# Attention: maxima of a pair of heads in one of two double banks, scores in a ring of three single banks, 64-row products

### What is the reference?

```python
G = H // Hkv                                     # 4 query heads per key head
Q = apply_rope((X @ Wq).reshape(Bs, Ts, H, dh))  # 2 x 1024 x 32 x 16
K = apply_rope((X @ Wk).reshape(Bs, Ts, Hkv, dh))
V = (X @ Wv).reshape(Bs, Ts, Hkv, dh)
scores = jnp.einsum('bkgtd,bksd->bkgts', Qh, Kh) / jnp.sqrt(jnp.float32(dh))
scores = jnp.where(causal[None, None, None], scores, -jnp.inf)
attn = jax.nn.softmax(scores, axis=-1)
out = jnp.einsum('bkgts,bksd->bkgtd', attn, Vh)
return out @ Wo
```

### What was edited?

The maxima of a pair of heads now lie side by side in one double bank, of which there are two, and one reduction of 128 partitions by 1024 columns takes both. The scores get three single banks, used in turn by the four heads of a unit, and each head has an exponential of its own. Products of maxima and scores span 64 rows for each head: the query stack is filled up with zeros, and each load of the query stack first writes zeros into its two rows of shifts, by two more DMA of two rows. The semaphore that counted filled banks is split by kind and by half. The diff below is cut to these parts; the rest adapts counts and slots.

```diff
@@ -448,15 +448,20 @@
     return s
 
 
-def pad_stack(nc, k_stack, padded):
+def pad_stacks(nc, q_stack, k_stack, padded):
 
     for j in range(2):
-        nc.gpsimd.memset(f32(k_stack[TILE * j + TILE // 2:TILE * (j + 1)]), 1.0).then_inc(padded, 1)
-
-
-def load_q_stack(sp, r, stack, b, kv, tc, loaded):
+        rows = slice(TILE * j + TILE // 2, TILE * (j + 1))
+        nc.gpsimd.memset(f32(k_stack[rows]), 1.0).then_inc(padded, 1)
+        nc.gpsimd.memset(f32(q_stack[rows]), 0.0).then_inc(padded, 1)
+
+
+def load_q_stack(sp, r, stack, b, kv, tc, loaded, zero=None):
 
     for j in range(2):
+        if zero is not None:
+            row = TILE * j + SHIFT_ROW
+            sp.dma_start(f32(stack[row:row + 2, :, tc * CH:(tc + 1) * CH]), zero).then_inc(loaded, 16)
         for part, half in enumerate((0, 0, 1)):
             row = TILE * j + DH * part
             sp.dma_start(f32(stack[row:row + DH, :, tc * CH:(tc + 1) * CH]),
...
-    BANKS = 3
+    BANKS = 2
+    SCORES = 3
...
-    PROLOGUE = 2 * NM + 2 * HEAD + 1
+    PROLOGUE = NM + HEAD + 1
     STEP = ring_of(None)[1]
+    assert STEP % BANKS == 0 and 2 * G * NU % SCORES == 0
 
...
-        s_ps = [ctx.enter_context(nc.psum_tensor(f"s_ps{i}", [P, 2, CH], F32)) for i in range(2)]
-        m_ps = [ctx.enter_context(nc.psum_tensor(f"m_ps{i}", [P, CH], F32)) for i in range(BANKS)]
+        s_ps = [ctx.enter_context(nc.psum_tensor(f"s_ps{i}", [P, CH], F32)) for i in range(SCORES)]
+        m_ps = [ctx.enter_context(nc.psum_tensor(f"m_ps{i}", [P, 2, CH], F32)) for i in range(BANKS)]
...
+        def score_bank(u, hp, j):
+            return (G * u + 2 * hp + j) % SCORES
 
...
-                        act.wait_ge(s["scored"], 2 * NU * g + 2 * u + hp + 1)
-                        nc.scalar.activation(probs[u % 3][:, 2 * hp:2 * hp + 2, off:], s_ps[hp][:, :, off:],
-                                             ACT.Exp).then_inc(s["exped"], 1)
+                        for j in range(2):
+                            act.wait_ge(scored[j], 2 * NU * g + 2 * u + hp + 1)
+                            nc.scalar.activation(probs[u % 3][:, 2 * hp + j, off:], s_ps[score_bank(u, hp, j)][:, off:],
+                                                 ACT.Exp).then_inc(s["exped"], 1)
...
-            def max_pair(slot, bank, p):
+            def max_pair(g, bank, p):
                 pair = PAIRS[p]
+                if len(pair) == 2:
+                    out, wide = negmax[:, :, :, :, 0], m_ps[bank][:].rearrange("p j (c h s) -> p j c h s", c=2, h=2)
+                else:
+                    tb, sc, hps, w = pair
+                    out = negmax[:, :, sc, hps[0]:hps[-1] + 1, tb - sc * (CH // P)]
+                    wide = m_ps[bank][:, :, 0:len(hps) * w].rearrange("p j (h s) -> p j h s", h=len(hps))
                 for j in range(2):
-                    src = m_ps[(bank + j) % BANKS]
-                    if len(pair) == 2:
-                        out, wide = negmax[:, :, j, :, 0], src[:].rearrange("p (c h s) -> p c h s", c=2, h=2)
-                    else:
-                        tb, sc, hps, w = pair
-                        out = negmax[:, sc, j, hps[0]:hps[-1] + 1, tb - sc * (CH // P)]
-                        wide = src[:, 0:len(hps) * w].rearrange("p (h s) -> p h s", h=len(hps))
-                    dve.wait_ge(s["filled"], slot + j + 1)
-                    nc.vector.tensor_reduce(out, wide, AX.X, ALU.max, negate=True).then_inc(s["drained"], 1)
+                    dve.wait_ge(maxima[j], NM * g + p + 1)
+                nc.vector.tensor_reduce(out, wide, AX.X, ALU.max, negate=True).then_inc(s["drained"], 1)
 
...
-                        if i == 0 and not (isinstance(slot, int) and slot + j < BANKS):
-                            pe.wait_ge(s["drained"], slot + j - BANKS + 1)
+                        if i + j == 0 and not (isinstance(slot, int) and slot < BANKS):
+                            pe.wait_ge(s["drained"], slot - BANKS + 1)
                         last[j] = nc.tensor.matmul(
-                            m_ps[(bank + j) % BANKS][:, i * w:(i + 1) * w],
-                            qs[par][TILE * j:TILE * j + SHIFT_ROW, hp, tb * P:(tb + 1) * P],
-                            ks[par][TILE * j:TILE * j + SHIFT_ROW, sc * CH:sc * CH + w], start=(i == 0),
+                            m_ps[bank][:, j, i * w:(i + 1) * w],
+                            qs[par][TILE * j:TILE * (j + 1), hp, tb * P:(tb + 1) * P],
+                            ks[par][TILE * j:TILE * (j + 1), sc * CH:sc * CH + w], start=(i == 0),
                             stop=(diag >= CH and i == len(parts) - 1), skip_group_check=True)
                 if diag < CH:
                     for half, mask in enumerate((r.mask_lo, r.mask_hi)):
                         for j in range(2):
                             rows = slice(TILE * j, TILE * (j + 1))
-                            out = m_ps[(bank + j) % BANKS][:, 0:len(parts) * w].rearrange("p (h s) -> p h s", h=masks)
+                            out = m_ps[bank][:, j, 0:len(parts) * w].rearrange("p (h s) -> p h s", h=masks)
                             last[j] = nc.tensor.matmul(out[:, :, diag + TILE * half:diag + P], r.unit_r[rows, half],
                                                        mask[rows, 0:masks], start=False, stop=(half == 1),
                                                        skip_group_check=True)
                 for j in range(2):
-                    last[j].then_inc(s["filled"], 1)
+                    last[j].then_inc(maxima[j], 1)
 
             def scores(g, u, hp, par):
                 tc, sb, off = width(u)
-                if not (isinstance(g, int) and g == 0 and u == 0):
-                    pe.wait_ge(s["exped"], 2 * NU * g + 2 * u + hp - 1)
                 for j in range(2):
-                    rows = slice(TILE * j, TILE * j + ROWS)
-                    last = nc.tensor.matmul(s_ps[hp][:, j, off:], ks[par][rows, sb * P:(sb + 1) * P],
-                                            qs[par][rows, hp, tc * CH + off:(tc + 1) * CH], start=True, stop=True)
-                last.then_inc(s["scored"], 1)
+                    rows = slice(TILE * j, TILE * (j + 1))
+                    n = G * u + 2 * hp + j
+                    if not (isinstance(g, int) and g == 0 and n < SCORES):
+                        pe.wait_ge(s["exped"], G * NU * g + n - SCORES + 1)
+                    nc.tensor.matmul(s_ps[score_bank(u, hp, j)][:, off:], ks[par][rows, sb * P:(sb + 1) * P],
+                                     qs[par][rows, hp, tc * CH + off:(tc + 1) * CH], start=True,
+                                     stop=True).then_inc(scored[j], 1)
 
```

More of the change, by code:

```diff
@@ L366, in rotate @@
                 nc.gpsimd.tensor_tensor(o[:, :, 1], c[:, :, 1], sn[:, :, 0], ALU.add).then_inc(s["rot_done"], 1)
-            pad_stack(nc, r.k_stack0, s["padded"])
-            pool.wait_ge(s["padded"], 2)
+            pad_stacks(nc, r.q_stack0, r.k_stack0, s["padded"])
+            pool.wait_ge(s["padded"], 4)
             add_bias(0)
@@ L435, in step @@
                         sp.wait_ge(stored[i], 32 * TB // 2)
-                    sp.wait_ge(s["padded"], 2)
+                    sp.wait_ge(s["padded"], 4)
                     load_k_stack(sp, r, r.k_stack0, 0, 0, s["stack_in"])
@@ L546, in ring_of @@
                 slots[what] = at
-                at += 2 if what[0] == "pair" else 1
+                at += 1
         return slots, at
-    PROLOGUE = 2 * NM + 2 * HEAD + 1
+    PROLOGUE = NM + HEAD + 1
     STEP = ring_of(None)[1]
+    assert STEP % BANKS == 0 and 2 * G * NU % SCORES == 0
     def ring_start(g):
@@ L557, in ring_start, with ring_bank @@
         return PROLOGUE + ring_of(0)[1] + (g - 1) * STEP
-    def ring_bank(g, par):
-        return (ring_start(g) if isinstance(g, int) else PROLOGUE + ring_of(0)[1] + (par + BANKS - 1) * STEP) % BANKS
+    def ring_bank(g):
+        return (ring_start(g) if isinstance(g, int) else PROLOGUE + ring_of(0)[1]) % BANKS
     with ExitStack() as ctx:
@@ L569, in phase_attention @@
         probs = [sb_(f"probs{i}", [P, G, CH]) for i in range(3)]
+        zero = sb_("zero_rows", [2, 2, CH])
         negmax = sb_("negmax", [P, 2, 2, 2, TB])
@@ L575, in phase_attention @@
         rden = sb_("rden", [P, CH // P, G])
-        s_ps = [ctx.enter_context(nc.psum_tensor(f"s_ps{i}", [P, 2, CH], F32)) for i in range(2)]
-        m_ps = [ctx.enter_context(nc.psum_tensor(f"m_ps{i}", [P, CH], F32)) for i in range(BANKS)]
+        s_ps = [ctx.enter_context(nc.psum_tensor(f"s_ps{i}", [P, CH], F32)) for i in range(SCORES)]
+        m_ps = [ctx.enter_context(nc.psum_tensor(f"m_ps{i}", [P, 2, CH], F32)) for i in range(BANKS)]
         o_ps = ctx.enter_context(nc.psum_tensor("o_ps", [P, CH], F32))
-        s = semaphores(nc, ctx, "a", "padded q0_in0 q0_in1 q0_in2 q1_in0 q1_in1 q1_in2 k_in0 k_in1 k_in2 v_ready filled "
-                 "drained maxed combined shift_hi shift_in0 shift_in1 shift_in2 "
```

(74 more changed lines are left out.)

6 lines of the change are left out of this document (3 added, 3 removed).

### What does the profiler show before the change?

The page is one execution under the profiler, slowest core; times in us unless marked ns, Lnnn a source line. Parts: engine busy times, 40 slices in busy tenths (PEclk is TensorE's granted clock), DMA queues, the critical chain, the costliest instruction groups (busy, mean ns, idle before and its releaser), DMA issues. The chain is left out here.

```text
span 1348.1 us, 23482 instructions
## 1 busy us (share of the span) xinstructions
PE 1174.7 (87%) x7578; PEld 823.9 (61%) x7578; DVE 817.2 (61%) x1411; ACT 553.3 (41%) x830; POOL 432.5 (32%) x540
## 2 busy tenths in 40 slices
PE   3899968999999999999999789779788499999797
PEld 2688845554545545444443267668677388888585
DVE  1566558668685676786785067557532066667476
ACT  1222100556564464564567623242433155555310
POOL 3343310111111111111111232111254477877563
PEclk9899965669695797997899989879999699999898
DMA  9122340011111111111110000030000378998645
GB/s 259 51 79 78 107 136 1 13 37 37 37 38 38 28 41 31 37 38 37 37 38 2 2 25 0 8 128 1 1 1 1 118 233 297 311 315 311 209 132 188
DMA packets 94572, 117.40 MB, mean 87 GB/s; under 512 B 30435, under 2 KB 56163, under 8 KB 94486
## 3 DMA queue, kind: packets, MB, share of 16 engines
q1 hardware_dynamic: 83206, 89.11, 20.6%
q0 software_dynamic: 8544, 24.67, 6.0%
q10 hardware_dynamic: 2736, 2.43, 0.7%
HBM read 80.45 MB, written 35.18 MB: 86 GB/s over the span
## 5 line engine op out<-in xcount | busy, mean ns | idle before, releaser
L707 DVE TENSOR_REDUCE negmax<-m_ps 128x1 f32<-128x512 f32 (+3 forms) x608 | 369.1, 656 | 120.2 <-PE m_ps L813 73.2
L689 ACT ACTIVATE probs<-s_ps 128x1024 f32<-128x1024 f32 (+3 forms) x384 | 289.8, 810 | 283.0 <-PE s_ps L825 282.9
L803 PE MATMUL m_ps<-k_stack,q_stack 48*128 48x512 f32 (+3 forms) x768 | 239.6, 494 | 39.7 <-DVE negmax L707 13.2
L803 PEld LDWEIGHTS m_ps<-k_stack,q_stack 48*128 48x128 f32 x768 | 117.5, 226 | 203.6 <-DVE negmax L707 146.0
L666 POOL TENSOR_SCALAR_AFFINE_SELECT probs<-probs 128x512 f32<-128x512 f32 x128 | 81.2, 634 | 497.3 <-ACT probs L689 497.3
L839 PE MATMUL o_ps<-probs,v_cur 128*32 128x512 f32 (+3 forms) x1536 | 187.9, 566 | 0.8 <-ACT o_sb L676 0.4
L825 PE MATMUL s_ps<-q_stack,k_stack 50*128 50x512 f32 (+3 forms) x768 | 139.0, 417 | 7.2 <-ACT probs L689 6.0
L1474 PE MATMUL bo_ps<-vb,gate 128*128 128x128 f32 x576 | 89.6, 296 | 19.8 <-POOL gate L1251 11.8
L825 PEld LDWEIGHTS s_ps<-q_stack,k_stack 50*128 50x128 f32 x768 | 81.7, 220 | 31.5 <-ACT probs L689 24.3
L1474 PEld LDWEIGHTS bo_ps<-vb,gate 128*128 128x128 f32 x576 | 81.1, 206 | 30.9 <-issue 15.0
L1272 ACT ACTIVATE gate<-bs_ps 128x512 f32<-128x512 f32 (+1 forms) x96 | 46.7, 491 | 111.9 <-PE bs_ps L1460 111.5
(11 more groups left out here) (261 smaller groups left out, 2329.4 us busy)
## 6 DMA issues: line engine op xcount, KB each, us to landing
AN<-in_ew_dram SPq DMA_DIRECT2D x93, 256.0 KB, 4.0
slot_y<-y_out SPq DMA_DIRECT2D x31, 512.0 KB, 6.1
q_stack<-qk_turned SPq DMA_DIRECT2D x192, 64.0 KB, 2.3
k_stack<-qk_turned SPq DMA_DIRECT2D x96, 64.0 KB, 2.3
qk_turned<-qkT_h SPq DMA_DIRECT2D x16, 320.0 KB, 2.6
qk_turned<-qkT_l SPq DMA_DIRECT2D x16, 320.0 KB, 3.1
Y<-in_X_dram SPq DMA_DIRECT2D x4, 1024.0 KB, 12.0
x_rows<-AN SPq DMA_DIRECT2D x1, 4096.0 KB, 13.6
```

The costliest lines, as they stand in the source:

```text
L689: nc.scalar.activation(probs[u % 3][:, 2 * hp:2 * hp + 2, off:], s_ps[hp][:, :, off:], ACT.Exp).then_inc(s["exped"], 1)
L707: nc.vector.tensor_reduce(out, wide, AX.X, ALU.max, negate=True).then_inc(s["drained"], 1)
L803: last[j] = nc.tensor.matmul(m_ps[(bank + j) % BANKS][:, i * w:(i + 1) * w], qs[par][TILE * j:TILE * j + SHIFT_ROW, hp, tb * P:(tb + 1) * ...
```

### What were the times without the change?

| | us |
|---|---|
| time, median of three runs (lowest, highest) | 1353.31 (1350.24, 1359.82) |
| profiled execution: its own time, and its span | 1349.94, 1348.1 |
| TensorE matmuls busy | 1174.7 (87%) |
| VectorE busy | 817.2 (61%) |
| ScalarE busy | 553.3 (41%) |
| first and last product of maxima begin at | 182.8 and 724.8 |
| last exponential begins at | 769.7 |
| L707, all reductions of maxima (608) | 369.1 |
| L707, mean of one of 128x384, from 200 to 700 us | 0.553 |
| L689, all exponentials (384) | 289.8 |
| L689, idle before them for the scores of L825 | 282.9 |
| L803, idle of the weight load before the maxima, for reductions of L707 | 146.0 |
| L825, idle of the weight load before the scores, for exponentials of L689 | 24.3 |
| mean granted clock of TensorE | 0.882 |

### What happened to the run time?

Change in run time: +6.9%.

| | before | after |
|---|---|---|
| median, us (runs; lowest to highest) | 1351.78 (4; 1341.26 to 1359.82) | 1443.49 (4; 1432.32 to 1457.79) |
| profiled execution, its span | 1349.94, 1348.1 | 1432.32, 1430.3 |
| ratio with its 95% interval | | 1.0688 (1.0628 to 1.0748) |
| attention, first product of maxima to last scaling of the output, us | 182.8 to 773.6 | 185.0 to 855.8 |
| all that follows it, us | 574.5 | 574.5 |

The change made the kernel 6.9% slower. The ratio compares fast runs alone; the run of 1457.79 us, with a lower granted clock (0.857 against 0.869 to 0.880), is not in it. In the profiled executions 80 of the 82 us of difference lie in attention and 2 before it, and the opening, up to the first score product, became 7 us shorter.

The account below looks back on a forecast made before the run. Attention was taken as a three-engine loop, VectorE's 46 instructions making about 30 us a step at full clock, with TensorE's speed counting too. 1353 less 9 (opening), less 8 (14 steps), plus 6 (end): 1342 us, range 1312 to 1374.

Parts of the forecast that it names:

- opening, to the first score product: Start of attention, where some 35 pairs run with little beside them: 8 to 10 us back, 9 in the sum.
- the 14 steps that follow: Attention steps after the opening: about 0.6 us less in each, 8 us in all.
- the last two steps: End of attention, said to have no maxima: about 3 us lost in each, 6 us in the sum.
- The wait itself: Fourth score product waits for its unit's first exponential: TensorE stands about 0.7 us in each of 12 units, 8 a step.
- the gain set against it: TensorE's waits for VectorE in attention, some 10 us a step: most is won back and offsets the 8 us standing.
- Wide reductions: VectorE in attention: two reductions of 684 ns become one of 1024 columns, saving 2 to 3 us a step.
- ScalarE's extra instructions: ScalarE in attention: one 1021 ns exponential becomes two of 601 ns, adding about 4 us a step.
- The zero rows: Products of maxima and scores: no streamed column changes and the loads are early; no time was set for them.
- The prediction's way to slower: Attention: TensorE's standing lowers the granted clock; three more steps at 0.68 cost 30 us, 1372 us; slower by over 1%: 0.28.

### Why was the prediction wrong?

Predicted were 1342 us, within 1312 to 1374; the changed kernel took 1443.49, against 1351.78 before. The sum had three terms. Read from the two profiled executions, they came out so:

| | predicted, us | measured, us |
|---|---|---|
| opening, to the first score product | -9 | -7.3 (52.2 to 44.9) |
| the 14 steps that follow | -8 | +56 (469.6 to 525.3) |
| the last two steps | +6 | +32 (69.0 to 100.6) |

**The main cause is the ring of three for the scores.** A unit has four score products and three banks, so the fourth waits for the first exponential of its own unit, and everything behind it in TensorE's order waits too. With a pair of maxima issued into that wait, and nothing else changed, the kernel took 1333.5 us, 110 less. With the pair behind all four products it took 1427.4. On the kernel before, the ring of three with single exponentials took 1582.0 us, and four banks with the same exponentials 1340.6. The Trainium skill, "PSUM — Partial Sum Buffer" (Specifications), gives eight banks for a partition; the change spends exactly eight (four for maxima, three for scores, one for the output), so the wide maxima were paid for with the bank that the scores needed.

**The wait itself was foreseen, and not priced too low.** The prediction set 0.7 us for it in each unit (0.51 us from the first score product to the exponential, 0.60 for the exponential, less 0.4 of streaming), 8 us a step. In a unit with one pair of maxima the trace shows 2.56 us against 1.82, 0.74 more. Units with two pairs grew less (2.95 us against 2.79 in the 384-column one). A step grew by 4.7 us at the full clock (30.5 to 35.2) and by some 8 at the lower one.

**The step that failed is the gain set against it.** The prediction held that the change also removes much of some 10 us a step in which TensorE waits for VectorE, so that with the wait of 8 us a step still came out 0.6 us shorter. That gain was not there. The 10 us were waits of weight loads. A case from the kernel before:

```profile
687.56 1.06 PE L839 MATMUL o_ps<-probs,v_cur 128*32 128x512 f32 x8
688.55 0.19 PEld L803 LDWEIGHTS m_ps<-k_stack,q_stack 48*128 48x128 f32 x2 [0.84 <-DVE negmax L707]
```

The weight load waits 0.84 us, and all the while the value products run: nothing is lost. The waits of the weight loads in the kernel before, from 235 to 700 us (total us, times, longest):

```profile
PEld m_ps L803 <- DVE negmax L707: 116.4, 193, 1.7
```

The waits of its matmuls in the same stretch:

```profile
PE m_ps L803 <- issue: 7.9, 3, 2.9
PE m_ps L803 <- DVE negmax L707: 6.1, 22, 0.4
PE m_ps L803 <- DMA k_stack<-qk_turned: 5.7, 7, 1.3
PE s_ps L825 <- ACT probs L689: 0.5, 2, 0.2
```

Only 6.1 us, 0.4 us a step, was idle time of the matmuls for reductions, so faster reductions had about that to give. A run agrees: in the kernel of 1333.5 us, with double banks, wide reductions and most of the new wait filled, steps at the full clock last 30.5 to 31.0 us, no less than before. And the matmuls of the changed kernel in the same stretch:

```profile
PE s_ps L836 <- ACT probs L700: 52.2, 139, 0.5
PE m_ps L813 <- issue: 8.7, 3, 3.0
PE m_ps L813 <- DVE negmax L717: 6.2, 10, 0.7
```

They wait for VectorE as before, 6.2 us, and for ScalarE 52.2 us and not 0.5. The Trainium skill, "TensorE: Matmul & The Clock Gate" (What happens when you issue a matmul), says that only weight loads are pulled ahead while matmuls keep program order; the trace agrees, as the value products begin at 497.25, right behind the late fourth product.

**Wide reductions.** They saved VectorE 17 us in all (369.1 to 352.3), 1.1 us a step, where 2 to 3 had been expected. The prediction took the mean length of one reduction, 684 ns, for its price, but two in a row took 1.29 us. Off the path, they brought only the opening: the four kernels with double banks reached the first score product in 43.6 to 44.9 us, the four without in 52.1 to 52.2. With short rows, the kernel with double banks took 1579 us and the one without 1582.

**ScalarE's extra instructions.** Predicted as 4 us a step of busy time; they cost 33 us in all (553.3 to 586.7), 2 a step, again because neighbours overlap and half of the exponentials are shorter than 512 columns. None of it shows in the time: with four banks and single exponentials the kernel was 0.5% faster than before (0.9945, 0.9901 to 0.9990), though banks that come free one by one may hide a small cost there.

**The zero rows.** The prediction held that they change nothing since no more columns are streamed. On the kernel before they alone took it to 1326.9 us, a ratio of 0.9821 (0.9762 to 0.9879), with steps at the full clock no shorter and the granted clock of whole executions at 0.903 to 0.914, where the kernel before had 0.872 to 0.897. In the changed kernel they are worth more: with short rows it took 1579 us, 136 more.

**The clock.** The prediction's way to slower was a lower clock, worth 30 us. From 235 to 700 us the changed kernel did not have one (0.86 against 0.83 before), because the longer rows held it up: with short rows the granted clock of whole executions was 0.722 to 0.787, and with them 0.857 to 0.880. At the end it did. The last step of the kernel before, then that of the changed kernel:

```profile
732.00:774.00 42.00, 34.60 (x261) 11.98 (x260) 3.29 (x10) 31.35 (x44) 7.72 (x13) 0.96 0.01 2
```

```profile
795.00:856.00 61.00, 52.33 (x258) 18.57 (x257) 2.89 (x9) 34.30 (x80) 7.61 (x12) 0.69 0.00 1
```

No maxima run here, the fourth product's wait stays empty, the clock goes from 0.96 to 0.69, and the step takes 61 us instead of 41. TensorE idles only 1.3 us more than before (8.7 against 7.4 us); the rest of the loss is in longer products. The step before that had a clock of 0.79 instead of 1.00. The last two steps together lost some 32 us, where 6 were predicted; the prediction held that neither has maxima, but only the last has none, since products of maxima begin until 724.8 us in the kernel before and until 782.3 in the changed one. The Trainium skill, "TensorE: Matmul & The Clock Gate" (A second HAM failure mode: psum-queue depth-cycling), tells of a kernel whose clock oscillates because TensorE idles briefly between bursts as it cycles through PSUM banks. The runs agree: on the kernel before, with short rows, the ring of three with its waits of at most 0.5 us each had a granted clock of 0.65 from 235 to 700 us, and four banks 0.90.

What stays open is why rows of zeros raise the granted clock. The runs show that the rows of the products do it and not the loads; no run varied their number further. How the 110 us split between lost time and lost clock is worked out from the steps, not measured apart.

### What carries over to other kernels?

Before a wait is counted as a gain, look at whose it is: idle time of the weight load under running matmuls cost nothing here (116.4 us of it, with 6.1 us of the matmuls), idle time of the matmul did. In an engine that issues in order, a ring shorter than one round of its users makes the last of them wait for the first of the same round, so either give the round its fourth bank or put independent work in front of the last user; here that one move was worth 110 us. It works only where such work is left: in the last step, which has no maxima, the loss stayed. When a bank is moved from one ring to another, price the loser's wait first, and do not set a gain against it that was read from another engine's idle time.

### What did the runs show of the hardware?

Filling products of 48 and 50 rows up to 64 with zeros streams not one column more, but raised TensorE's granted clock: on the kernel before it was 0.872 to 0.897 over whole executions (19 runs, median 1351.4 us) and with the zeros 0.903 to 0.914 (6 runs, 1326.9 us); with the ring of three, double banks and short rows it was 0.722 to 0.787 (4 runs, 1579 us) and with the zeros 0.857 to 0.880 (4 runs, 1443 us). The two levels, 1.2 and 2.4 GHz, show in the same instructions of the changed kernel: eight value products of 512 columns took 1.07 us at a granted clock of 1.00 and 1.93 at 0.50.

Short waits cost more than their length. In the kernel with short rows and the ring of three, score products stood 59.8 us in all, none longer than 0.5 us, and the kernel lost 230; its granted clock from 235 to 700 us was 0.65, and 0.90 with a fourth bank.

The mean length of an instruction is more than what each adds in a row of them: two reductions of 128 by 512, 684 ns each by the mean, took 1.29 us together, and four exponentials of 128 by 512, 603 ns each, took 2.06.
